# Cosine attention head: GpSimd sums every second unit's exponentials, ScalarE copies half of the output, one transfer queue

**Profile.** How to read it: one execution, slowest core, us unless ns; L and a number is a source line. 1 busy time by engine, 2 the same in 40 slices (tenths; PEclk the granted TensorE clock), 3 DMA queues, 4 the chain that set the end, 5 groups by cost and what they waited for, 6 DMA issues and landing times. The chain is left out here.

```text
span 13854.6 us, 257731 instructions
## 1 busy us (share of the span) xinstructions
PE 12890.2 (93%) x97380; PEld 11587.5 (84%) x97380; DVE 11768.6 (85%) x13330; ACT 11328.5 (82%) x13111; POOL 8365.0 (60%) x5488
## 2 busy tenths in 40 slices
PE   8999879999999999999999999999999887889975
PEld 6878669999999999999999999999888666778863
DVE  3444679999999999999999999999888888978852
ACT  3323579999999999999999999999877777879931
POOL 0000279999999999999999999999600000000056
PEclk9999989999999999999999999999999999999977
DMA  3010442232223223223313313313200004510065
GB/s 104 16 34 16 148 127 86 69 91 89 67 90 93 67 86 97 73 79 96 93 56 100 99 46 103 109 33 106 73 20 14 29 27 191 207 33 26 6 211 177
DMA packets 1124587, 1139.03 MB, mean 82 GB/s; under 512 B 119520, under 2 KB 993056, under 8 KB 1115744
## 3 DMA queue, kind: packets, MB, share of 16 engines
q1 hardware_dynamic: 1054736, 901.72, 21.2%
q0 software_dynamic: 69456, 233.27, 5.5%
HBM read 726.23 MB, written 408.62 MB: 82 GB/s over the span
## 5 line engine op out<-in xcount | busy, mean ns | idle before, releaser
L1849 ACT ACTIVATE distances_diff<-distances_aq,distances_aks 128x1024 f32<-128x1024 f32 x7680 | 7998.3, 1143 | 169.0 <-DMA distances_aq<-rows 125.9
L1810 PE MATMUL distances_d_ps<-ident,distances_diff 128*128 128x128 f32 x61440 | 7218.5, 275 | 112.5 <-ACT distances_diff L1849 107.9
L1810 PEld LDWEIGHTS distances_d_ps<-ident,distances_diff 128*128 128x128 f32 x61440 | 6696.1, 141 | 569.0 <-ACT distances_diff L1849 512.4
L1769 POOL TENSOR_TENSOR distances_p_acc<-distances_p_acc,distances_p_max 128x1024 f32<-128x1024 f32 x2048 | 4887.6, 2387 | 71.7
L1865 DVE SCALAR_TENSOR_TENSOR distances_m_ps<-distances_bq,distances_dks,distances_m_ps 128x1024 f32<-128x1024 f32 x2560 | 3285.9, 1284 | 29.2 <-DMA distances_bq<-rows 26.9
L1865 DVE SCALAR_TENSOR_TENSOR distances_m_ps<-distances_fq,distances_dks,distances_m_ps 128x1024 f32<-128x1024 f32 x2560 | 3287.8, 1284 | 7.8 <-DMA distances_fq<-rows 4.0
L1764 POOL TENSOR_SCALAR distances_p_max<-distances_pq,distances_pks 128x1024 f32<-128x1024 f32 x2048 | 2279.4, 1119 | 3.6 <-DMA distances_pq<-rows 2.9
L741 POOL DMA_DIRECT2D attended<-l_o x64 | 45.6, 713 | 1562.8 <-DVE l_o L939 1488.8
L421 PE MATMUL attend_o_ps<-attend_v,attend_t 128*128 128x256 f32 x4096 | 957.4, 379 | 0.0
L917 DVE TENSOR_TENSOR l_t<-l_t_ps,l_t 128x512 fp32r<-128x512 f32 x1024 | 690.3, 687 | 210.6 <-ACT l_t L970 203.0
L379 POOL DMA_DIRECT2D t<-attend_o x64 | 34.6, 541 | 1316.1 <-DVE attend_o L505 1316.1
(11 more groups left out here) (253 smaller groups left out, 15600.1 us busy)
## 6 DMA issues: line engine op xcount, KB each, us to landing
dist<-distances_d SPq DMA_DIRECT2D x512, 512.0 KB, 3.7
distances_d<-dist SPq DMA_DIRECT2D x256, 512.0 KB, 5.4
l_s<-dist SPq DMA_DIRECT2D x32, 4096.0 KB, 12.2
distances_aq<-rows SPq DMA_DIRECT2D x80, 1536.0 KB, 15.9
distances_fq<-rows SPq DMA_DIRECT2D x32, 1536.0 KB, 8.7
distances_bq<-rows SPq DMA_DIRECT2D x32, 1536.0 KB, 10.5
parts<-project_sT POOLq DMA_DIRECT2D x32, 1152.0 KB, 5.7
distances_pq<-rows POOLq DMA_DIRECT2D x16, 1536.0 KB, 7.9
```

The source lines that it names most:

```text
L1769: pool.tensor_tensor(p_acc[:, u, :], p_acc[:, u, :], p_max[:, n % 3, :], ALU.add).then_inc(sum_done, 1)
L1810: mm = pe.matmul(d_ps[:, par, t * P:(t + 1) * P], src[:, t * P:(t + 1) * P], ident[:, :], is_transpose=True, start=start and t * P % BANK ...
L1849: act.activation(diff[:, (N_SCALAR * g + n) % TURN, :], aq_sb[:, n, :], ACT.Abs, bias=aks_sb[:, half, t, n:n + 1], scale=0.5).then_inc(abs ...
```

**Old kernel.**

| what | value |
| --- | --- |
| time, median of 3 runs (lowest to highest) | 13855.81 us (13851.7 to 13867.07) |
| profiled execution: its time, its span | 13856.36 us, 13854.6 us |
| cosine stage: first score matmul, last store issued | 10821.2 us, 11492.57 us |
| in the stage: VectorE low parts, sums, busy | 313.1 us, 303.2 us |
| ScalarE exponentials, high parts, busy | 263.2 us, 266.7 us |
| TensorE matmuls L1128, both forms of L1141, busy | 287.2 us, 189.5 + 165.3 us |
| granted clock in five stretches of 70 to 90 us inside groups | 0.95 to 1.00 |

**Task.**

```python
def _cosine(q, k, v):
    qn = q / jnp.linalg.norm(q, axis=-1, keepdims=True)
    kn = k / jnp.linalg.norm(k, axis=-1, keepdims=True)
    logits = jnp.einsum('bne,bme->bnm', qn, kn)
    return jnp.einsum('bnm,bme->bne', jax.nn.softmax(logits, axis=-1), v)
```

**Patch.** Four parts. GpSimd adds the exponentials of the odd units into sums of its own, VectorE those of the even units. VectorE adds the two sums at a group's end. ScalarE copies the first half of a group's output out of PSUM, VectorE the second half. Loads of values and stores of outputs move from GpSimd's queue to SyncE's. An odd unit's exponential now waits also until GpSimd has added the exponential that was in its ring buffer. The parts of the diff that declare buffers and semaphores are left out.

```diff
@@ -1071,6 +1077,9 @@
 
         @block.sync
         def _(sp):
+            out_tiles = out.rearrange("(t p) d -> p t d", p=P)
+            v_tiles = v.rearrange("(t p) d -> p t d", p=P)
+
             def load_q(g):
                 if g >= 2:
                     sp.wait_ge(s_ready, TILES * (g - 1))
@@ -1085,35 +1094,44 @@
                     sp.dma_start(sb.bitcast(F32)[:, at], dram[:, b * N + at.start:b * N + at.stop]
                                  ).then_inc(k_in[c], 16)
 
-            for b in range(B):
-                for g in range(HALF * b, HALF * (b + 1)):
-                    load_q(g)
-                    if g == HALF * b:
-                        for c in range(CHUNKS):
-                            load_k(b, c)
+            def load_v(b, c):
+                if b:
+                    sp.wait_ge(pv_done, TILES * (HALF * b - 1) + CHUNK * (c + 1))
+                sp.dma_start(v_sb.bitcast(F32)[:, c * CHUNK:(c + 1) * CHUNK, :],
+                             v_tiles[:, b * TILES + c * CHUNK:b * TILES + (c + 1) * CHUNK, :]).then_inc(v_in[c], 16)
+
+            def store(g):
+                sp.wait_ge(o_done, g + 1)
+                sp.dma_start(out_tiles[:, g * QB:(g + 1) * QB, :], o_sb[:, g % 2, :, :]).then_inc(stored[g % 2], 16)
+
+            for g in range(GROUPS):
+                load_q(g)
+                if g % HALF == 0:
+                    for c in range(CHUNKS):
+                        load_k(g // HALF, c)
+                        load_v(g // HALF, c)
+                if g >= 2:
+                    store(g - 2)
+            for g in range(GROUPS - 2, GROUPS):
+                store(g)
+            for par in range(2):
+                sp.wait_ge(stored[par], 16 * (GROUPS // 2))
 
         @block.gpsimd
         def _(pool):
-            out_tiles = out.rearrange("(t p) d -> p t d", p=P)
-            v_tiles = v.rearrange("(t p) d -> p t d", p=P)
-
-            def load_v(b, c):
-                if b:
-                    pool.wait_ge(pv_done, TILES * (HALF * b - 1) + CHUNK * (c + 1))
-                pool.dma_start(v_sb.bitcast(F32)[:, c * CHUNK:(c + 1) * CHUNK, :],
-                               v_tiles[:, b * TILES + c * CHUNK:b * TILES + (c + 1) * CHUNK, :]).then_inc(v_in[c], 16)
-
-            def store(g):
-                pool.wait_ge(o_done, g + 1)
-                pool.dma_start(out_tiles[:, g * QB:(g + 1) * QB, :], o_sb[:, g % 2, :, :]).then_inc(stored[g % 2], 16)
-
-            for b in range(B):
-                for c in range(CHUNKS):
-                    load_v(b, c)
-                for g in range(HALF * b - (1 if b else 0), HALF * (b + 1) - (1 if b < B - 1 else 0)):
-                    store(g)
-            for par in range(2):
-                pool.wait_ge(stored[par], 16 * (GROUPS // 2))
+            for n in range(UNITS // 2):
+                y = 2 * n + 1
+                g, t = divmod(y, TILES)
+                to = odd_sums[:, g % 2, :]
+                pool.wait_ge(exp_done, y + 1)
+                if t == 1:
+                    if g >= 2:
+
+                        pool.wait_ge(total_done, g - 1)
+                    pool.tensor_copy(to, e_sb[:, y % RING, :]).then_inc(odd_done, 1)
+                else:
+                    pool.wait_ge(odd_done, n)
+                    pool.tensor_tensor(to, e_sb[:, y % RING, :], to, ALU.add).then_inc(odd_done, 1)
 
         @block.tensor
         def _(pe):
@@ -1133,6 +1151,7 @@
                 g, t = divmod(y, TILES)
                 if t == 0 and g:
                     pe.wait_ge(o_copied, g)
+                    pe.wait_ge(half_copied, g)
                 if t % CHUNK == 0:
                     pe.wait_ge(v_in[t // CHUNK], 16 * (g // HALF + 1))
                 pe.wait_ge(low_ready, y + 1)
@@ -1144,7 +1163,8 @@
 
             def end(g, slot):
                 pe.wait_ge(o_copied, g + 1)
-                pe.wait_ge(sum_done, TILES * (g + 1))
+                pe.wait_ge(half_copied, g + 1)
+                pe.wait_ge(total_done, g + 1)
                 for b in range(QB):
                     at = slice(b * P, (b + 1) * P)
 
@@ -1176,6 +1196,8 @@
                 if y >= RING:
 
                     act.wait_ge(low_ready, y - RING + 1)
+                    if y % 2:
+                        act.wait_ge(odd_done, (y - RING) // 2 + 1)
                 act.activation(e_sb[:, y % RING, :], s_ps[:, slot_of(y) % SLOTS, :], ACT.Exp).then_inc(exp_done, 1)
 
             def make_high(y):
@@ -1184,11 +1206,21 @@
                     act.wait_ge(pv_done, y - RING + 1)
                 act.copy(high[:, y % RING, :], e_sb[:, y % RING, :]).then_inc(high_ready, 1)
 
+            def take_half(g):
+                act.wait_ge(pv_done, TILES * (g + 1))
+                if g:
+                    act.wait_ge(o_turned, g)
+                act.copy(oT_sb[:, 0:BANK], o_ps[:, 0:BANK]).then_inc(half_copied, 1)
+
             for y in range(UNITS + 1):
+                g, t = divmod(y, TILES)
                 if y < UNITS:
                     exponentiate(y)
                 if y:
                     make_high(y - 1)
+                if g and t == SLOTS - 1:
+                    take_half(g - 1)
+            take_half(GROUPS - 1)
 
         @block.vector
         def _(dve):
@@ -1210,14 +1242,20 @@
                         dve.wait_ge(o_turned, g - 1)
                     dve.tensor_copy(to, e_sb[:, y % RING, :]).then_inc(sum_done, 1)
                 else:
-                    dve.wait_ge(sum_done, y)
+                    dve.wait_ge(sum_done, y // 2)
                     dve.tensor_tensor(to, e_sb[:, y % RING, :], to, ALU.add).then_inc(sum_done, 1)
+
+            def add_all(g):
+                dve.wait_ge(sum_done, TILES // 2 * (g + 1))
+                dve.wait_ge(odd_done, TILES // 2 * (g + 1))
+                dve.tensor_tensor(sums[:, g % 2, :], odd_sums[:, g % 2, :], sums[:, g % 2, :], ALU.add
+                                  ).then_inc(total_done, 1)
 
             def take_output(g):
                 dve.wait_ge(pv_done, TILES * (g + 1))
                 if g:
                     dve.wait_ge(o_turned, g)
-                dve.tensor_copy(oT_sb[:, :], o_ps[:, :]).then_inc(o_copied, 1)
+                dve.tensor_copy(oT_sb[:, BANK:], o_ps[:, BANK:]).then_inc(o_copied, 1)
 
             def finish(g):
                 s = s_ps[:, end_slot(g) % SLOTS, :].rearrange("p (b c) -> p b c", c=P)
@@ -1234,13 +1272,15 @@
                 g, t = divmod(y, TILES)
                 if g and t == SLOTS:
                     take_output(g - 1)
+                    add_all(g - 1)
                 if y:
                     make_low(y - 1)
-                if y < UNITS:
+                if y < UNITS and y % 2 == 0:
                     add(y)
                 if 1 <= g < GROUPS and t == AFTER:
                     finish(g - 1)
             take_output(GROUPS - 1)
+            add_all(GROUPS - 1)
             finish(GROUPS - 1)
```

More of the change, by code:

```diff
@@ L1035, in cosine @@
         sums = a.sb("sums", [P, 2, QW])
+        odd_sums = a.sb("odd_sums", [P, 2, QW])
         ones = a.sb("ones", [P, 1])
@@ L1048, in cosine @@
         sum_done = a.sem("sum_done")
+        odd_done = a.sem("odd_done")
+        total_done = a.sem("total_done")
         high_ready = a.sem("high_ready")
@@ L1052, in cosine @@
         o_copied = a.sem("o_copied")
+        half_copied = a.sem("half_copied")
         o_turned = a.sem("o_turned")
```

**Predicted.** VectorE was taken to bound the cosine stage: 110 us lost to exclusion, about 5 us more at group ends, 15 to 20 us given back by earlier copies. Forecast 13950 us, 8 times in 10 between 13780 and 14030 us.

**Outcome.** Change in run time: +0.92%.

The changed kernel takes 13983.3 us (median of 4 runs, 13981.18 to 13988.72), the kernel before beside it 13861.44 us (4 runs, 13851.7 to 13868.89). The ratio is 1.0092, 95% interval [1.0079, 1.0105]: 0.9% slower. The profiled executions span 13980.4 us and 13854.6 us, 125.8 us apart.

A forecast was written before the change was run, and what follows sets the result against it.

The forecast's parts named there:

- VectorE set the pace before, at 2.27 us a unit: Cosine stage: VectorE's low part and addition set the pace, two units taking 4.54 us; ScalarE's operations are shorter.
- The sign of the contention, read from another stage: Cosine stage: GpSimd's addition and VectorE's two-SBUF-input operations exclude each other much of the time; slower by over 0.2% with 0.65.
- Its size: Cosine stage: two units take 5.0 to 5.8 us, in the middle 5.4 us; the 128 pairs cost 110 us.
- The group ends: Eight group ends: half an output copy traded for a final addition, about 5 us more; earlier copy gives back 15 to 20.
- The transfers on one queue: Loads of values and stores of outputs on SyncE's queue: worth a few us at most.
- The other side: Cosine stage: GpSimd and VectorE overlap freely, unit 1.9 us, 95 us saved, kernel 13755 us; over 0.2% faster with 0.29.

**Why the prediction was right.**

The forecast was slower, 13950 us in a range of 13780 to 14030 us; 13983.3 us was measured, which is 121.9 us above the kernel before where 94 us had been forecast.

- **Main cause.** GpSimd's addition, which reads two SBUF tensors, and VectorE's operations, which read two SBUF tensors as well, exclude each other. With GpSimd's additions alone given back to VectorE the kernel took 13850.5 us, so they cost 132.8 us. With each replaced by a memset as long (2352 ns) under the same waits it took 13791.1 us. With them kept, but VectorE's low part and sum replaced by operations with one SBUF input, it took 13782.8 us. Neither the waits nor GpSimd's work as such costs the time.
- **VectorE set the pace before, at 2.27 us a unit.** Right. Its operations followed each other without a gap inside a group, and they still do in the changed kernel, where four units take 11.21 us instead of 9.08 us.
- **The sign of the contention, read from another stage.** Right. In the routing stage of the kernel before, a GpSimd operation of 880 ns rose to as much as 2037 ns beside a VectorE operation with two SBUF inputs. There GpSimd, with 156 elements a partition, was the loser, and VectorE's operation grew by 0.1 us at the most (1226 to 1332 ns). Here, with 1024 elements on both, both lose.
- **Its size.** This is the mis-sized term. The forecast took the middle of 5.0 and 5.8 us for two units, 5.4 us, on the thought that 0.7 to 0.8 us of GpSimd's 2.4 us might need no access. Measured are 11.21 / 2 = 5.6 us: VectorE is shut out for 2.2 us, so only 0.2 us of the 2.4 us leave it alone. Over 128 pairs 5.6 - 4.54 us make 136 us, where 110 us had been put down.
- **The group ends.** Right in sum. Five us were added for the final addition and 15 to 20 us taken off for an earlier output copy, a gain of 10 to 15 us. Measured from output copy to output copy, a group takes 98.8 us in the changed kernel (mean of six), of which 32 units at 11.21 / 4 us account for 89.7 us; before it was 83.3 us and 72.6 us. What a group takes beyond its units thus fell from 10.7 to 9.1 us, 13 us over eight groups. Of these 1.6 us a group, some 1.0 us is there also with GpSimd's additions back on VectorE (82.3 us a group), so it goes with the half copy or the queue; what the rest hangs on was not tried. 136 less 13 us is 123 us; 122 us were measured.
- **The transfers on one queue.** Right that they are small: together with the half copy they changed the time by 9.6 us, which is not told from nothing.
- **The other side.** Had both engines run side by side, the forecast said, the unit would fall to 1.9 us and the kernel to 13755 us (95 us off 13856 us would be 13761 us). The two kernels where they do run side by side took 13791.1 and 13782.8 us: that the time falls is right, but the gain is 69 and 77 us, where 95 us had been put down. In the first of the two a unit takes 1.93 us, which saves 87 us, and a group takes 74.4 us, of which 32 units are 61.8 us. Its end thus takes 12.6 us where it took 10.7 us before, which gives back 15 us over eight groups.

The Trainium skill, SBUF — State Buffer, section "SBUF: two separate sides", states the rule for two SBUF inputs against GpSimd's reads, and says that the loser waits out the other's whole instruction. The runs agree on what collides. On the length they differ a little: 2.2 us of an addition that takes 2.41 us by itself. Here the measurement decides.

**What to carry to other kernels.**

Before elementwise work is moved from VectorE to GpSimd, count the SBUF inputs of what stays on VectorE. If it reads two, and GpSimd's operation reads SBUF, each move here saved one VectorE operation (1.135 us) and cost GpSimd's operation nearly whole (2.2 us), though VectorE's own busy rows carried the loss. The two did run side by side where VectorE's operations read one SBUF tensor (13782.8 us) and where GpSimd only wrote (13791.1 us). In the distance stage, where VectorE's main operation takes its other input from PSUM, GpSimd's addition also stays at 2387 ns; no run here moved work in that stage. Look for the collision in any stage of the old trace where both engines work: a maximum far above the median can be its mark.

**What the runs showed of the hardware.**

- An addition of 128x1024 float32 on GpSimd takes 2409 ns beside one-input operations of VectorE and shuts a two-input operation of VectorE out for 2.2 us. If VectorE's comes first, GpSimd's waits and shows up to 3.5 us. The wait is counted as busy time of the loser.
- A memset of GpSimd leaves VectorE's tensor_tensor alone, but not VectorE's float32 copy from SBUF to SBUF. In the kernel where memsets stand for GpSimd's additions, by the tile view:

```profile
L1247 DVE TENSOR_TENSOR cosine_sums<-cosine_e,cosine_sums x120: 1215/1218/1221, 10831.0 to 11406.1; 128x1024 f32<-128x1024 f32 x120
L1244 DVE COPY cosine_sums<-cosine_e x8: 695/1307/1312, 10825.7 to 11335.3; 128x1024 f32<-128x1024 f32 x8
```

The addition never exceeds 1221 ns; the copy, 695 ns at its shortest, has a median of 1307 ns, and 688 ns in the mean where GpSimd does nothing. The Trainium skill, SBUF — State Buffer, section "Who interferes with whom", lists copies among the instructions that can enter a mode with both port pairs, and says that VectorE contends with GpSimd in such a mode; this trace agrees.
